# A decoder kernel's softmax attentions: a group's value products divided by key tile over two slots

## The edit

The value products of a group are divided by key tile. The first tile's four heads stay in the slot of before, behind the same waits; the second tile's four heads come one slot later, and only they signal the group as done. ScalarE's copy of two groups' sums moves from slots 1 and 9 to slots 2 and 10. TensorE's turns of the copied rows stay in slots 11 and 12. Number and sizes of all instructions are the same.

```diff
@@ -662,7 +662,7 @@
                         c = slice(P if causal else 0, TPB * T)
                         act.activation(prob[:, h % 8, c], ps[:, 2 + h % 2, c], ACT.Exp, scale=DH ** -0.5
                                        ).then_inc(s(L + "_exp"), 1)
-                    if k in (1, 9) and b >= 1:
+                    if k in (2, 10) and b >= 1:
 
                         gg = k // 8
                         act.wait_ge(s(L + "_pv"), G + G * (b - 1) + 2 * gg + 2)
@@ -1465,22 +1465,23 @@
                         last = pe.transpose(ps[:, 5, t * P:t * P + P], nmax[:, place(t), g, :], ident[:, :])
                     last.then_inc(s(L + "_t"), 1)
 
-                def values(b, g):
-                    pe.wait_ge(s(L + "_vaug"), G * b + g + 1)
-                    if g % 2 == 0:
-                        pe.wait_ge(s(L + "_oT"), TPB * b + g // 2 + 1)
-                    if causal:
-                        pe.wait_ge(s("xa1_sel"), H * b + HPG * g + HPG)
-                    else:
-                        pe.wait_ge(s(L + "_exp"), 2 + H * b + HPG * g + HPG)
-                    for t in range(TPB):
-                        for j in range(HPG):
-                            h = HPG * g + j
-                            first = P if causal and t else 0
-                            last = pe.matmul(ps[QUAD * j:QUAD * j + QUAD, 4, (g % 2) * T + first:(g % 2) * T + T],
-                                             vaug[:, t, h, :], prob[:, h % 8, place(t) * T + first:place(t) * T + T],
-                                             start=(t == 0), stop=(t == TPB - 1))
-                    last.then_inc(s(L + "_pv"), 1)
+                def values(b, g, t):
+                    if t == 0:
+                        pe.wait_ge(s(L + "_vaug"), G * b + g + 1)
+                        if g % 2 == 0:
+                            pe.wait_ge(s(L + "_oT"), TPB * b + g // 2 + 1)
+                        if causal:
+                            pe.wait_ge(s("xa1_sel"), H * b + HPG * g + HPG)
+                        else:
+                            pe.wait_ge(s(L + "_exp"), 2 + H * b + HPG * g + HPG)
+                    for j in range(HPG):
+                        h = HPG * g + j
+                        first = P if causal and t else 0
+                        last = pe.matmul(ps[QUAD * j:QUAD * j + QUAD, 4, (g % 2) * T + first:(g % 2) * T + T],
+                                         vaug[:, t, h, :], prob[:, h % 8, place(t) * T + first:place(t) * T + T],
+                                         start=(t == 0), stop=(t == TPB - 1))
+                    if t == TPB - 1:
+                        last.then_inc(s(L + "_pv"), 1)
 
                 def token_rows(b, t):
                     if t == 0:
@@ -1513,8 +1514,8 @@
                         stack_keys(*next_stack)
                     if k % HPG == 1 and (group := lagging(k, b, 5)):
                         transposed_maxima(group[0], group[1] // HPG)
-                    if k % HPG == 0 and (group := lagging(k, b, 12)):
-                        values(group[0], group[1] // HPG)
+                    if k % HPG < TPB and (group := lagging(k, b, 12 + k % HPG)):
+                        values(group[0], group[1] // HPG, k % HPG)
                     if k in (11, 12) and b >= 1:
                         token_rows(b - 1, k - 11)
                     if causal and k in (14, 15) and b >= 1:
```

## The program it belongs to

```python
# L0 self attention, after the rotary turn of q and k
scores = jnp.einsum('bqhd,bkhd->bhqk', q, k) / jnp.sqrt(HEAD_DIM)
attn = jax.nn.softmax(scores, axis=-1)
out = jnp.einsum('bhqk,bkhd->bqhd', attn, xv)
...
# L1 cross attention
scores = jnp.einsum('bhqd,bhkd->bhqk', q, k) / SQRT_DK
m = mask[:, None, :, None] + future[None, None, :, :]
scores = jnp.where(m != 0, NEG, scores)
attn = jax.nn.softmax(scores, axis=-1)
ctx = jnp.einsum('bhqk,bhkd->bqhd', attn, v).reshape(b, s, d)
return ctx @ WO
...
x = x + _L0_attn_ref(_layernorm(x, axis=-1), L0_attn_wq, L0_attn_wk, L0_attn_wv)
...
x = x + _L1_xattn_ref(_layernorm(x, axis=-1), ctx_1024, mask_BxS2_ik0, L1_xattn_WQ, L1_xattn_WK, L1_xattn_WV, L1_xattn_WO)
```

## Where the time went without the edit

| | |
|---|---|
| median of 3 runs | 464.69 us (463.19 to 468.07) |
| profiled execution | 465.66 us, its span 463.9 us |
| TensorE matmul busy | 428.5 us (92%) |
| VectorE busy | 344.3 us (74%) |
| ScalarE busy | 301.4 us (65%) |
| GpSimd busy | 143.0 us (31%) |
| chain that ended last | TensorE 69%, VectorE 15%, ScalarE 7% |
| granted TensorE clock, mean | 0.974 |

### One profiled run, no edit

One profiled execution on the slowest core, in us unless ns is written; L12 is line 12 of the kernel. 1 busy time (PEld: TensorE's weight loads), 2 busy tenths in 40 slices (PEclk: granted clock), 3 DMA queues, 4 the chain that ended last, 5 costly groups with the idle time before them and its releaser, 6 DMA issues.

```text
span 463.9 us, 8259 instructions
## 1 busy us (share of the span) xinstructions
PE 428.5 (92%) x2642; PEld 336.4 (73%) x2642; DVE 344.3 (74%) x987; ACT 301.4 (65%) x592; POOL 143.0 (31%) x224
## 2 busy tenths in 40 slices
PE   7999899999998977898988978999999999999997
PEld 6677777768646865677866646888788888888885
DVE  6656867888679886678687777686868686868665
ACT  1677577643285543366664676878787878787882
POOL 5572300214184103365546311212121212121220
PEclk9999999999998996699999999999999999999999
DMA  7513542000220000011110020202020202020201
GB/s 262 138 38 109 163 150 71 20 1 2 73 109 2 0 1 0 23 33 31 32 28 20 3 92 0 93 0 91 2 91 1 92 0 92 0 91 2 91 7 40
DMA packets 15334, 24.30 MB, mean 52 GB/s; under 512 B 5184, under 2 KB 11968, under 8 KB 13888
## 3 DMA queue, kind: packets, MB, share of 16 engines
q1 hardware_dynamic: 14864, 22.97, 15.2%
q10 hardware_dynamic: 432, 0.85, 0.5%
HBM read 19.55 MB, written 0.59 MB: 43 GB/s over the span
## 4 chain that ended last, share of the span: by engine, by line
PE 69%; DVE 15%; ACT 7%; issue 4%; POOL 3%; DMA 1%; POOLq 0%; SPq 0%; ACTq 0%; DVEq 0%
PE ps L1823 6%; PE ps L1860 6%; PE ps L1859 6%; PE ps L1858 6%; PE ps L1480 6%; PE ps L1825 6%; PE ps L1824 6%; PE ps L1437 6%; PE ps L1447 3%; DVE masked L955 3%; PE ps L1492 2%; DVE nmax L962 2%; PE ps L1806 1%; PE ps L1384 1%; PE ps L1347 1%
## 5 line engine op out<-in xcount | busy, mean ns | idle before, releaser
L1235 DVE TENSOR_TENSOR bigr<-ps,bigr 128x512 fp32r<-128x512 f32 x128 | 86.1, 688 | 44.2 <-ACT ps L805 43.3
L804 ACT ACTIVATE bigr<-ps,b 128x512 fp32r<-128x512 f32 x128 | 90.0, 703 | 30.8 <-PE ps L1825 30.8
L663 ACT ACTIVATE big<-ps 128x512 f32<-128x512 f32 (+1 forms) x128 | 69.1, 549 | 47.1 <-PE ps L1447 45.2
L805 ACT ACTIVATE ps<-ps,b 128x512 f32<-128x512 f32 x128 | 86.9, 679 | 0.0
L537 POOL TENSOR_TENSOR xnT<-xnT,big 128x512 f32<-128x512 f32 x30 | 39.0, 1299 | 137.4 <-DVE big L1243 137.4
L1437 PE MATMUL ps<-bigr,qk 128*128 128x256 f32 (+1 forms) x256 | 62.8, 332 | 5.9 <-DVE nmax L962 2.6
L962 DVE TENSOR_REDUCE nmax<-ps 128x2 f32<-128x512 f32 x64 | 42.8, 689 | 19.2 <-PE ps L1437 18.8
L1437 PEld LDWEIGHTS ps<-bigr,qk 128*128 128x128 f32 x256 | 40.5, 197 | 20.1 <-issue 10.9
L1823 PE MATMUL ps<-k1hi,w1hi 128*128 128x512 f32 x128 | 52.1, 407 | 2.3 <-DVE bigr L1235 2.3
L955 DVE CUSTOM_DVE_ANT_0 masked<-ps,later 128x128 f32<-128x128 f32 (+1 forms) x128 | 39.2, 352 | 16.5 <-PE ps L1437 15.8
L1825 PE MATMUL ps<-k1lo,w1hi 128*128 128x512 f32 x128 | 50.7, 396 | 0.0
(11 more groups left out here) (220 smaller groups left out, 786.1 us busy)
## 6 DMA issues: line engine op xcount, KB each, us to landing
big<-gates SPq DMA_DIRECT2D x8, 1024.0 KB, 4.6
bigr<-qk SPq DMA_DIRECT2D x112, 32.0 KB, 1.9
wi<-in_wi SPq DMA_DIRECT2D x4, 512.0 KB, 4.3
wo<-in_wo SPq DMA_DIRECT2D x4, 512.0 KB, 4.7
big<-in_sel SPq DMA_DIRECT2D x1, 1024.0 KB, 6.3
wo<-in_w SPq DMA_DIRECT2D x1, 1024.0 KB, 4.8
wi<-in_w SPq DMA_DIRECT2D x1, 1024.0 KB, 6.9
x<-in_x SPq DMA_DIRECT2D x2, 256.0 KB, 3.3
```

The source lines that it names most:

```text
L663: act.activation(prob[:, h % 8, c], ps[:, 2 + h % 2, c], ACT.Exp, scale=DH ** -0.5).then_inc(s(L + "_exp"), 1)
L804: act.activation(ghi[:, u % 2, c, :], ps[:, c, :], ACT.Gelu_apprx_tanh, bias=b1[:, u % E1, c:c + 1])
L805: act.activation(ps[:, c, :], ps[:, c, :], ACT.Gelu_apprx_tanh, bias=b1[:, u % E1, c:c + 1]).then_inc(s("ff1_gel"), 1)
L1235: v.tensor_tensor(glo[:, u % 2, c, :], ps[:, c, :], ghi[:, u % 2, c, :].bitcast(f32), ALU.subtract).then_inc(s("ff1_glo"), 1)
```

## Timing with the edit

The kernel now needs 1.9% more time.

The changed kernel takes 473.7 us (median of 4 runs, 472.67 to 474.61), the kernel before 466.31 us beside it. The ratio is 1.0189, 95% interval 1.0148 to 1.0229: 7 to 11 us slower. One of the twelve executions of the kernel before that stand beside the experiments further down took 812.66 us, at full clock, and no ratio uses it; why it was slow is not known.

A forecast was written before the change was run, and what follows sets the result against it. The prediction took TensorE, busy nearly without a break, to set the pace. From 464.7 us it took 3 for waits, added 4 for bursts and 2 for the copy: 467.7, with 467.0 us likeliest, range 461.5 to 471.0.

The forecast's parts named there:

- a price for each burst of 32-column products: On TensorE, 0.16 us fixed for each of 32 more runs of value products; 3 to 5 us added, 4 in the sum.
- a wait for the later copy: TensorE waits about 0.5 us for ScalarE's copy of the sums, eight times; 4 us, half given back, so 2 added.
- fewer waits for row maxima: VectorE and ScalarE get scores half a burst sooner; of TensorE's 5.9 us of waits, 2 to 4 go, 3 in the sum.
- The rival: Posed with the experiments: the later copy of the sums makes the whole loss, 6 to 8 us; no chance given.
- the prediction's own way to a faster kernel: Bursts nearly free, copy fits in, nearly all maxima waits and gaps go: 459.5 us; chance of over 1% faster 0.13.

## Review

### Why the prediction was wrong: the price of a burst, and the wait for the copy

The prediction said 467.0 us, no change that matters, from 461.5 to 471.0. It came out at 473.7 us against 466.3, 1.9% slower. All three of its mechanisms are there: a price for each burst of 32-column products, a wait for the later copy, and fewer waits for row maxima. The first two were sized at half of what they cost, and the sum therefore came out on the wrong side of 1%.

**The main cause: 32 more bursts of 32-column products, 8.5 us.** A burst here is a run of value products, each on 32 of the array's 128 columns, and the change makes two of every one. With the products divided in two bursts inside the old slot, and the copy where it was, the two attentions grew by 4.6 and 3.9 us, 0.27 us for each burst; about 0.5 us of it is a stretch at half clock in that execution. The prediction put a burst at 0.16 us and all of them at 3 to 5 us. Its error was where it measured: only from a burst's start to the next scores. There it was nearly right, for two bursts of eight take 0.57 + 0.57 us where one of sixteen takes 1.00, which is 0.14 us more. But that leaves out the scores on both sides. Behind a burst, a score product's next start comes after 0.34 us, where it is 0.24 us behind other products of the scores' own type (fp32r); ahead of a burst it comes after 0.33 us against 0.24. One group of the first attention took 1.97 us with two bursts where it took 1.64 us with one: 0.33 us, twice the figure of the prediction. Waits took little of it off: in the first attention they stayed the same, and in the second the turns' wait for VectorE fell from 3.6 to 2.4 us, while sixteen more bursts still cost 3.9 us.

The trace shows what a burst holds up. Behind a burst that ends in products of 256 columns, of sixteen or of eight, the weight load for the next full-width product begins 0.41 us after the last load of the burst, near the end of the burst's products. Where the last products stream 128 columns, as in the second attention, it is 0.20 us (kernel before; start us, duration us, and in brackets the idle time of the weight loads before it):

```profile
240.69 0.30 PEld L1437 LDWEIGHTS ps<-bigr,qk 128*128 128x128 f32 x2 [0.20 <-issue]
```

**The later copy of the sums, 4.1 us instead of 2.** The prediction saw the missing slack: ScalarE's copy ended at 69.70 us, and TensorE's turns that read it began at 69.82. It priced the wait at 0.5 us, eight times, and then halved the 4 us, because VectorE would catch up meanwhile. The wait was sized well and the halving was wrong. With the products divided, moving the copy back and forth is worth 4.1 us: the attentions take 88.0 and 85.7 us with the later copy and 85.4 and 84.2 us with the earlier one. The waits that the later copy brings there are 0.47, 0.47 and 0.70 us in the first attention and 0.37, 0.37 and 0.61 in the second, together 3.0 us; a fourth in the first attention, behind its last value product, is 0.72 us with either place of the copy. Nothing was given back, and about 1 us more came on top, which no run explains.

With the products undivided and the copy alone moved, the attentions grew by 3.7 and 0.4 us. About 1.4 of the 3.7 us belong to a stretch of that execution at a granted clock of 0.50. The other batches grew by 0.87 and 0.69 us for waits of 0.47 and 0.49 us. In the second attention nearly all was swallowed, since the turns there wait for VectorE anyway.

**The gain, 3.9 us, was forecast right (2 to 4 us).** Two bursts in one slot cost 8.5 us, two bursts over two slots, with the old place of the copy, 4.6 us; so the spreading gives back 3.9 us, or about 3.4 without the stretch at half clock in the first of these kernels. TensorE's idle time ahead of the scores for maxima was 5.7 us in the first and 2.4 us in the second, 3.3 us less. The prediction took all 5.9 us of that idle time before the change for waits for row maxima; 4.6 of them were (2.6 us in the first attention, 2.0 in the second).

The terms add up: dividing the products over two slots costs 4.6 us (8.5 for the bursts less 3.9 given back), and the later copy on top of it 4.1, together the 8.7 us by which the two attentions grew in the changed kernel (6.0 + 2.7 us). The rival, that the copy alone makes the loss, falls: with the copy in its old place the kernel was still 1.0% slower (ratio 1.0097, 1.0062 to 1.0132). So does the prediction's own way to a faster kernel, a burst with hardly any fixed cost.

Two things stay open. Each kernel has one profiled execution, and a stretch at half clock in the midst of an attention, which two of the five have, is worth 0.5 to 1.4 us there; the parts of the sum are no surer than that. And that the price comes from the change of column width, rather than from some other trait of these products, is argued from the traces. The full-width turns are float32 products as well. The scores' weight load follows theirs at once, and the scores ahead of them keep their 0.24 us, so those two parts of the price belong to the bursts. But the score product behind a turn takes 0.32 us to the next start, nearly the 0.34 us behind a burst, so that part may come from the change between float32 and fp32r operands. No kernel with the value products at full width was run.

### What to carry to other kernels

Here each more run of 32-column products between full-width ones cost about 0.3 us beyond its columns. So keep such runs whole, and spread them only where the waits that go are worth more than that, each time. Price an interruption from the last normal step ahead of it to the first normal step behind it, not from its own first to last instruction. Before a producer moves by one slot, lay the end of its present output beside the start of its reader: here 0.12 us were left, and the move cost 4.1 us. Before two traces are subtracted, lay their granted clocks side by side: a stretch at half clock in one of them passed for about 1.4 us of the edit's cost.

### What the runs showed that was not expected

The fixed part of a burst does not shrink with the number of its products: eight take 0.57 us to the next scores where sixteen take 1.00 us, and the weight load behind them starts 0.41 us after the last load of the burst in both cases. It does go with the width of the last products, 0.41 us behind 256 columns and 0.20 behind 128. Inside a burst the loads do overlap: eight loads of 32 columns, of 0.11 us each, are done within 0.16 us.
